# A graph message kernel on one core: VectorE's masks ahead of its listing, tile and taken-edge work a quarter iteration apart, table stores after early gathers

### What does this kernel compute?

```python
src = node_feature[edge_src]
parts = [relu(node_feature)]
for t in range(T):
    msg = relu(src @ W_e[t].T + b_e[t])
    msg = where((edge_type == t)[:, None], msg, 0)
    parts.append(segment_sum(msg, edge_dst, num_segments=N))
agg = concatenate(parts, axis=1)
for t in range(T):
    o = agg @ W_n[t].T + b_n[t]
    updated = where((node_type == t)[:, None], o, updated)
out = layernorm(x + (updated + x))
```

### Which lines change?

Four parts. The store of table batch b first waits until a number of early gathers have landed (14 for batch 0, four more for each batch after). In the set-up VectorE's masks and the copy of the iota into PSUM come directly behind the closing up; the listing of the first set of taken edges follows them, and the second set, the unpacking and a memset follow the first four one-hot matrices. In iterations 2 to 43 the pieces of a tile's end and of the taken edges move between the groups, on VectorE and on TensorE: the stage add goes behind group 0, the end of the layer norm (`finish_y`) is done an iteration later, the one-hots of the next taken edges are cut in two, the choice of early messages (`early_select`) goes into the next iteration, and the first node matrices are issued behind group 1 and the others behind group 2. The last iteration has an order of its own.

```diff
...
 FREE_RUN = 26
+PACE_FROM, PACE_STEP = 14, 4
 NE = (ET + 1) // 2
...
 NB = (NT - 1) // XB
+PACES = NB + 1
+def pace_of(q):
+    return min(max(0, -(-(q + 1 - PACE_FROM) // PACE_STEP)), PACES - 1)
+PACED = [sum(pace_of(q) == m for q in range(ET)) for m in range(PACES)]
 assert NB * XB == NT - 1 and NB == 12
...
-        x_gathered, e_turned, e_copied, e_made = sem("x_gathered"), sem("e_turned"), sem("e_copied"), sem("e_made")
+        x_gathered = [sem(f"x_gathered{m}") for m in range(PACES)]
+        e_turned, e_copied, e_made = sem("e_turned"), sem("e_copied"), sem("e_made")
         e_biased, e_masked, e_ready, e_hot, e_summed = (
...
             def store_half(b, par, half):
                 sp.wait_ge(tab_ready, 2 * b + half + 1)
-                dest = table[bass.ds(b * (XB * P * T), XB * P * T), :].rearrange("(p j t) d -> p j (t d)", j=XB, t=T)
+                dest = table[b * (XB * P * T):(b + 1) * (XB * P * T), :].rearrange("(p j t) d -> p j (t d)", j=XB, t=T)
                 sp.dma_start(dest[:, half * XH:(half + 1) * XH, :], tab[:, par, half * XH:(half + 1) * XH, :]
...
-            with sp.Fori(0, NB // 2) as k:
-                for par in range(2):
-                    for half in range(2):
-                        store_half(2 * k + par, par, half)
+            for b in range(NB):
+                sp.wait_ge(x_gathered[b], 16 * PACED[b])
+                for half in range(2):
+                    store_half(b, b % 2, half)
...
                 pool.indirect_dma_start(xg[:, q, :], None, x, bass.IndirectOffsetOnAxis(ap=rows, axis=0)
-                                        ).then_inc(x_gathered, 16)
+                                        ).then_inc(x_gathered[pace_of(q)], 16)
             def gather(slot, rows, signal):
...
                     finish_x(extra, 1, first=extra == 0)
+                if j > 0:
+                    dense_relu(j if j > 1 else 0)
                 if early:
                     early_copy(j)
-                if j > 0:
-                    dense_relu(j if j > 1 else 0)
                 if fin:
...
-            def list_dense():
-                dve.wait_ge(setup_copied, IDX_UNIT)
-                for s in range(SETS):
-                    for k in range(DENSE // 8):
-                        first, last = dense_window(k)
-                        among = dense_f[s][:, first:last]
-                        eight = dense_list[:, DENSE * s + 8 * k:DENSE * s + 8 * k + 8]
-                        link(dve.max(eight, among))
-                        if k + 1 < DENSE // 8:
-                            link(dve.match_replace(among, eight, among, 0.0))
+            def list_dense(s):
+                for k in range(DENSE // 8):
+                    first, last = dense_window(k)
+                    among = dense_f[s][:, first:last]
+                    eight = dense_list[:, DENSE * s + 8 * k:DENSE * s + 8 * k + 8]
+                    link(dve.max(eight, among))
+                    if k + 1 < DENSE // 8:
+                        link(dve.match_replace(among, eight, among, 0.0))
+            def unpack_dense():
                 dve.tensor_reduce(least[:, :], dense_list, AX.X, ALU.min)
...
             spans()
-            list_dense()
-            dve.memset(acc[:, 1, HALF:HALF + 2 * R], 0.0).then_inc(acc_zeroed, 1)
             dve.wait_ge(hot_iota_set, 1)
...
-            def dense_onehot(j):
+            def dense_onehot(j, only=None):
...
                     dve.wait_ge(d_turned, j)
-                for s in range(SETS):
+                for s in range(SETS) if only is None else (only,):
                     wanted = din[:, j % 2:j % 2 + 1, :, s * DENSE:(s + 1) * DENSE]
...
-            def iteration(j, fin=True, extra=None, more=True):
+            def iteration(j, extra=None, more=True):
                 bases_of = load_bases(j, 0 < j <= NE)
-                if j > 1:
+                if not more:
                     finish_acc(j - 2, j - 2, 0, sums_ahead(j), j)
...
                 for g in range(NG):
+                    if g == FIN and j > 1:
+                        dense_add(j, sums_ahead(j, g), (bases_of[0], bases_of[2]))
                     dve.wait_ge(group_summed, NG * j + g + 1)
...
                         one_hot(j + 1, g)
-                    if g == 0 and j > 1:
+                    if g == 1 and j > 1:
                         dve.wait_ge(stage_acc[0], j - 1)
                     if g == FIN + 1 and not more:
...
                     if g == FIN and extra is not None:
                         dve.wait_ge(stage_acc[1], extra + 1)
-                    if g == (FIN if j == 1 else FIN + 1) and j > 0:
+                    if g == FIN and j > 0:
                         dve.wait_ge(d_added, 2 * (j + 1 if j > 1 else j))
+                    if g == 0 and j == 2:
+                        dve.wait_ge(d_added, 2 * j)
                     add_sums(sums_ahead(j, g), bases_of[g])
-                    if g == 1 and 0 < j <= NE:
-                        early_add(j - 1, bases_of[NG])
-                    if g == 1 and j < NE:
-                        early_hot(j)
-                    if j == 1:
-                        if g == 0:
+                    if g == 0:
+                        if j > 1 and more:
+                            finish_acc(j - 2, j - 2, 0, sums_ahead(j), j)
+                        if j > 1:
+                            dense_hot(j)
+                        if j == 1:
                             dense_hot(0)
-                        if g == 1:
+                        if 0 < j <= NE:
+                            early_select(j - 1)
+                        if j > 2 and not more:
+                            finish_y(j - 3, j - 3)
+                    if g == 1:
+                        if 0 < j <= NE:
+                            early_add(j - 1, bases_of[NG])
+                        if j < NE:
+                            early_hot(j)
+                        if j > 2 and more:
+                            finish_y(j - 3, j - 3)
+                        if j == 1:
                             first_of = load_bases(0, False)
...
                             dense_onehot(1)
-                        if g == FIN:
+                        if j > 1 and more:
+                            dense_onehot(j + 1, 0)
+                        if not more:
+                            dve.wait_ge(fin_y[0], j - 2)
+                            finish_h(j - 2, j - 2)
+                        if extra is not None:
+                            finish_acc(ORDER[extra], extra, 1, sums_ahead(j, g) + 1, j)
+                    if g == FIN:
+                        if j == 1:
                             dense_mask(1)
                             dense_hot(1)
-                        if g == FIN + 1:
+                            self_masks()
+                        if j > 1 and more:
+                            dense_onehot(j + 1, 1)
+                        if not more:
+                            finish_y(j - 2, j - 2)
+                            finish_acc(j - 1, j - 1, 0, sums_ahead(j, g) + 1, NI)
+                    if g == FIN + 1:
+                        if j == 1:
                             dense_add(1, sums_ahead(j, g) + 1, (bases_of[0], bases_of[2]))
-                    if j > 1:
-                        if g == 0:
-                            dense_hot(j)
-                        if g == FIN:
-                            dense_add(j, sums_ahead(j, g) + 1, (bases_of[0], bases_of[2]))
-                    if g == FIN + 1 and more:
-                        dense_onehot(j + 1 if j > 0 else 0)
-                    if g == (FIN if more else 1) and j > 1:
-                        finish_h(j - 2, j - 2)
-                    if g == (FIN + 1 if more else FIN) and j > 1:
-                        finish_y(j - 2, j - 2)
-                    if g == FIN + 1 and j < NE:
-                        early_select(j)
-                    if g == FIN and j == 1:
-                        self_masks()
-                    if g == 1 and extra is not None:
-                        finish_acc(ORDER[extra], extra, 1, sums_ahead(j, g) + 1, j)
-                    if g == FIN and not more:
-                        finish_acc(j - 1, j - 1, 0, sums_ahead(j, g) + 1, NI)
+                        if j < 2:
+                            dense_onehot(j + 1 if j else 0)
+                        if j > 1 and more:
+                            finish_h(j - 2, j - 2)
                 if not more:
...
+            list_dense(0)
             dve.wait_ge(iota_moved, 1)
...
             for g in range(NG):
                 one_hot(0, g)
+            list_dense(1)
+            unpack_dense()
+            dve.memset(acc[:, 1, HALF:HALF + 2 * R], 0.0).then_inc(acc_zeroed, 1)
             first_rows()
...
             dve.wait_ge(acc_zeroed, 1 + 1 + 1 + 1 + 8 + 8)
-            iteration(0, False)
+            iteration(0)
             self_types()
...
             def early_turn(i):
                 if i == 0:
```

(31 more changed lines are left out.)

### What did one profiled run look like?

How to read it: one execution, slowest core, us unless ns; L and a number is a source line. 1 busy time by engine, 2 the same in 40 slices (tenths; PEclk the granted TensorE clock), 3 DMA queues, 4 the chain that set the end, 5 groups by cost and what they waited for, 6 DMA issues and landing times. The chain is left out here.

```text
span 962.3 us, 13019 instructions
## 1 busy us (share of the span) xinstructions
PE 724.2 (75%) x4200; PEld 572.2 (59%) x4200; DVE 676.5 (70%) x1499; ACT 148.6 (15%) x396; POOL 679.2 (71%) x718
## 2 busy tenths in 40 slices
PE   5690166867787787787887887887887878888876
PEld 3360055655576576676676666766766757666664
DVE  6999785666567667667667677667667676566564
ACT  3391100101011111111111111111111110111111
POOL 7887577457577777777777777777777777777671
PEclk9795557989899999999999999999999998999999
DMA  8586122332233233343233333233343353233320
GB/s 248 165 307 152 44 79 63 89 58 83 66 101 84 77 105 83 78 106 84 75 105 84 77 107 83 78 104 83 77 105 84 90 143 86 77 109 84 80 78 26
DMA packets 65777, 94.03 MB, mean 98 GB/s; under 512 B 16497, under 2 KB 49233, under 8 KB 65711
## 3 DMA queue, kind: packets, MB, share of 16 engines
q0 software_dynamic: 22432, 45.99, 19.0%
q1 hardware_dynamic: 40577, 43.14, 15.1%
q10 hardware_dynamic: 2702, 4.08, 1.4%
HBM read 80.23 MB, written 12.92 MB: 97 GB/s over the span
## 5 line engine op out<-in xcount | busy, mean ns | idle before, releaser
L618 POOL DMA_INDIRECT tab<-message_table,idx_t x630 | 594.6, 944 | 241.7 <-issue 188.1
L1096 DVE TENSOR_TENSOR work<-key_t,ps 128x378 f32<-128x378 f32 (+1 forms) x180 | 108.5, 604 | 187.7 <-PE ps L1475 182.8
L1475 PE MATMUL ps<-work,tab 128*128 128x126 f32 x1260 | 178.4, 283 | 10.3 <-DMA tab<-message_table,idx_t 7.4
L1475 PEld LDWEIGHTS ps<-work,tab 128*128 128x128 f32 x1260 | 162.4, 196 | 32.4 <-issue 14.0
L1554 PE MATMUL ps<-wn_t,stage 128*128 128x384 f32 x294 | 119.0, 518 | 53.1 <-DVE stage L1249 52.1
L1492 PEld LDWEIGHTS ps<-first_wide,tab 128*128 128x128 f32 x450 | 68.8, 237 | 50.5 <-issue 48.5
L1492 PE MATMUL ps<-first_wide,tab 128*128 128x128 f32 x450 | 77.7, 334 | 24.8 <-DVE first_wide L1175 24.8
L1554 PEld LDWEIGHTS ps<-wn_t,stage 128*128 128x128 f32 x294 | 49.8, 195 | 77.4 <-DVE stage L1249 60.0
L614 POOL DMA_INDIRECT xg<-in_x,esrc_t x67 | 78.6, 1172 | 20.4 <-issue 17.1
L1505 PE MATMUL ps<-we_t,order_f 128*128 128x128 f32 x540 | 85.5, 298 | 6.7 <-DVE order_f L1184 6.7
L1505 PEld LDWEIGHTS ps<-we_t,order_f 128*128 128x128 f32 x540 | 73.4, 205 | 12.8 <-DVE order_f L1184 6.9
(11 more groups left out here) (229 smaller groups left out, 960.4 us busy)
## 6 DMA issues: line engine op xcount, KB each, us to landing
tab<-message_table,idx_t POOLq DMA_INDIRECT x630, 2.5
message_table<-tab SPq DMA_DIRECT2D x24, 384.0 KB, 3.9
dst_raw<-dense_types SPq DMA_DIRECT2D x45, 192.0 KB
wn_raw<-message_table SPq DMA_DIRECT2D x22, 384.0 KB, 3.4
src_wide<-dense_lists SPq DMA_DIRECT2D x45, 128.0 KB
xg<-in_x SPq DMA_DIRECT2D x11, 256.0 KB
work<-in_x ACTq DMA_DIRECT2D x10, 256.0 KB, 5.1
out<-xg SPq DMA_DIRECT2D x10, 256.0 KB
```

Of the source, the lines that this page charges most:

```text
L618: pool.indirect_dma_start(msg[:, slot, :], None, table, bass.IndirectOffsetOnAxis(ap=rows, axis=0)).then_inc(signal, 16)
L1096: dve.tensor_tensor(hot[:, first:first + n, :].rearrange("p c (t w) -> p c t w", w=WIN), keys.broadcast_to((P, n, T, WIN)), iota_win.rearr ...
L1475: ins = pe.matmul(sums_bank(nth), msg[:, column, :], hot[:, column, :], start=(c == 0), stop=(c == n - 1))
```

### How long did it take before?

| | |
|---|---|
| median of 3 runs | 966.87 us (966.03 to 967.52) |
| the profiled execution's own time | 964.12 us |
| its span | 962.3 us |
| mean granted TensorE clock | 0.912 of full |
| TensorE matmuls busy | 724.2 us (75%) |
| VectorE busy | 676.5 us (70%) |
| GpSimd busy | 679.2 us (71%) |
| ScalarE busy | 148.6 us (15%) |
| TensorE (L1554) waiting for VectorE's stage add (L1249), 240 to 780 us | 31.0 us in 21 waits |

### Did it help?

Faster: a run takes 3.3% less time than it did.

The kernel with the change takes 932.91 us (median of 8, 930.41 to 935.88) against 965.36 us before on the same chip; the ratio is 0.9666, 95% interval 0.9646 to 0.9686. The profiled execution took 933.32 us, with a span of 931.5 us.

A forecast was written before the change was run, and what follows sets the result against it. The prediction took GpSimd's gathers as the bound (630 x 1.248 = 786 us, taking 828 with waits). From 966.9 us it took 26 for the iterations and 4 for the set-up: 937 us, range 923 to 957.

The forecast's parts named there:

- The gathers set the pace, and their waits are what can be won: Iterations: 630 GpSimd gathers need 786 us, take 828; of 42 us of waits about 26 come back.
- The stage add's new place, with the taken edges' make in front of the node matrices, should take that wait out: Iterations: TensorE's standing still for the stage add (31.0 us) goes, and most of the middle's 21.6 us of gather waits.
- The forecast's support: Iterations: TensorE is busy for 75% of the span, so without the wait a round is below its gathers' 17.47 us.
- The way to the other side: Iterations: TensorE waits for VectorE's 3 us choice in each of 35 iterations; round 18.5 us, 994 us; chance of slower 0.09.
- The listing is moved, not removed: Set-up: VectorE still does all the listing before iteration 0 (131.27 us), so an earlier gather start is hardly worth anything.
- 4 us from the set-up: Set-up: VectorE saves its idle time of 4.2 us, counted as 4 us.
- the 85 to 90 forecast: Set-up: the paced table stores should be done by 85 to 90 us, before the gathers need them.
- The gathers' start at 92 us: Set-up: masks ahead of the listing let the message gathers start near 92 us instead of 115.71.
- The end, as it was or a microsecond or two less: End of the kernel: stays as it is, or loses a microsecond or two because TensorE lags less.

The follow-up runs named there:

- the set-up part alone: Kernel before with paced table stores, VectorE's masks ahead of the listing and the split listing, iterations as before: 965.81 us, ratio 0.9997.
- the iterations' part alone: Kernel before with the new order in the iterations on TensorE, VectorE and ScalarE, set-up of before: 935.31 us, ratio 0.9688.

### Why was the prediction right, and its mechanism not?

The main cause of the 32 us: the choice of early messages (`early_select`), 3.0 us of VectorE at the end of an iteration, stood in front of the mask and the stage add that TensorE waited for, and made the round of both engines longer than the 14 gathers it should hide behind. The change puts it behind group 0 of the next iteration. That move alone, in the kernel before, gave 929.9 us (ratio 0.965); the whole change with it undone took 1030.0 us (1.069). The rounds of iterations 8 to 36 fell from 17.96 to 17.48 us, which is the gathers' own rate. The forecast of 937 us came close to the 932.9 measured because the change holds this move, which the forecast had only as a danger; for the gain it named another one. In that the number was lucky.

- **The gathers set the pace, and their waits are what can be won: right.** The forecast counted 42 us of waits and expected 26 back in the iterations, most of it in the middle. Between iterations 3 and 37 it was 25.6 (11.8 in iterations 3 to 7, 13.8 in 8 to 36), and the waits for TensorE from 240 to 780 us fell from 21.6 to 0.1 us.
- **"The stage add's new place, with the taken edges' make in front of the node matrices, should take that wait out": this step failed.** The row "TensorE waits for the stage add" named the last instruction of a row on VectorE, not the one that made it late. With the stage add, the matrices and the make moved alone (all matrices behind group 1, where the change splits them between groups 1 and 2) the kernel took 1007.9 us, slower than before: TensorE then waited for the mask instead, 45.9 us between 240 and 780 us, which stands behind the same 3.0 us. The forecast's support, that TensorE is busy for only 75% of the span and so its round should fit into 17.47 us, does not carry: the same work took 19.06 us a round there and 20.21 in the whole change with the choice back at its old place. The order decided, not the amount of work.
- **The way to the other side was the cause of the gain.** The forecast feared that the choice, now in front of its consumer, would cost TensorE up to 3 us a round and make the time 994 us. (Its sum adds 0.9 us to each of 35 rounds; but the rounds before were 17.96 us already, so its own 18.5 us would give 966.9 + 35 x 0.54 - 4 = 982 us.) In the trace with that move alone the choice ends at 516.1 us and its consumer starts at 516.65 without a recorded wait: it fits beside TensorE's make and sums of group 1.
- **The listing is moved, not removed: right; 4 us from the set-up: wrong.** With the set-up part alone the kernel took 965.8 us (ratio 0.9997). The sum still came out because 4.2 us were won up to iteration 3 by other means: 3.6 of them also come with the iterations' part alone. VectorE did lose its 4.2 us of idle time, but the paced stores, the last of them issued at 91.8 us instead of the 85 to 90 forecast and the 75.7 before, made it wait 5.4 us for the table in front of the masks. Without the pacing the whole change took 927.3 us (ratio 0.963 instead of 0.967), and iteration 0 began at 125.1 instead of 131.1 us. So moving the masks did save time, and what the forecast missed is the cost of the pacing. The gathers' start at 92 us was wrong as well; the early gathers ended at 105.4 us, since the pacing hardly made them faster (1148 ns in the mean, 1153 without it, 1172 before).
- **The end, as it was or a microsecond or two less: right in size by chance.** From iteration 42 to the last gather it took 57.9 us instead of 54.4, and what follows the last gather 15.4 instead of 19.9. With the choice alone moved the first of the two was 51.3 us (905.33 - 854.08), with the whole new order of the iterations alone 57.7, so it is another part of that order that costs there. In iterations 42 and 43 TensorE waits 4.3 us each for the mask, behind an extra tile's layer norm on VectorE; that this is the cause was not tried.

### What carries over to other kernels?

When the profile says that one engine waits for an instruction of another, look at what that engine did directly before it: the piece to move is the long one whose result is not needed yet, not the short one that is named as the releaser. Before several moves are made together, time each alone; here one gave the whole gain (929.9 us alone, against 935.3 with all moves in the iterations on the same chip), three others made together without it were a loss of 43 us, and the pacing cost about 4 us, a difference at the edge of the noise. A busy share below 100% does not say that a round fits behind its slowest engine; the loop of waits between two engines does. A rate that one engine sets (14 x 1.248 = 17.47 us) is the bound for a round. The 0.5 us above it in each of 29 rounds were 13.8 us here; nearly as much again (11.8 us) came from iterations 3 to 7, where the rounds were longer (20.3 us in the mean before, 17.9 after). Probably the engines still trail the gathers there, since VectorE begins iteration 0 some 15 us after the first gather (131.27 and 115.71 us).

### What did the runs show of the hardware?

Longer waits of TensorE went with a lower clock. In the kernel with the stage add moved alone, a round in which the make waited 1.76 us for the mask had its first half at full speed and its second half at half clock, six equal matmuls each (timeline of TensorE):

```profile
605.06 0.94 PE L1511 MATMUL ps<-we_t,order_f 128*128 128x128 f32 x6 [1.76 <-DVE order_f L1184]
...
606.09 1.65 PE L1511 MATMUL ps<-we_t,order_f 128*128 128x128 f32 x6
```

After a wait of 4.3 us in the kernel after, both halves are slow:

```profile
857.36 1.65 PE L1535 MATMUL ps<-we_t,order_f 128*128 128x128 f32 x6 [4.32 <-DVE order_f L1192]
...
859.15 1.65 PE L1535 MATMUL ps<-we_t,order_f 128*128 128x128 f32 x6
```

The granted clock is 1.00 in the first of these four stretches and 0.50 in the other three, the two levels of 2.4 and 1.2 GHz; the 0.84 or 0.95 of a round or a longer window is a mean of the two. The Trainium skill, "TensorE: Matmul & The Clock Gate", Part 1, says that a gate in front of the array passes all or only half of the clock's pulses by how busy TensorE has been of late. The traces agree on the two levels, 0.94 against 1.65 us for the same six matmuls, and in both cases shown the half level came after a wait.

In the kernel with the stage add moved alone, the rounds of iterations 8 to 36 at full clock took 17.70 us in the mean, less than the 17.96 of the kernel before; the rounds with a clock of 0.83 to 0.91 took 20.03. So the whole loss of these iterations, 32 us, stands in rounds of reduced clock. But their waits for the mask are longer too, 1.8 to 2.3 us against 0.4 to 0.6 in ten of the twelve rounds at full clock. With the choice back in the whole change, 3.9 us of waiting in a round went with a granted clock of 0.84 and a round of 20.2 us, and no round of these iterations was at full clock. No run separates the wait from the clock, so how much of the 43 and 68 us lost is clock stays open. Where the engines have room behind the gathers a lower clock costs nothing: with the choice alone moved the clock from 300 to 780 us was 0.94, against 0.96 before, and the rounds were 17.48 us.
